# An attention kernel on one core: the stored image of the odd queries is dropped, and the even columns are masked after loading

## The chip, the core and the metric

The kernel runs on one core of a Trainium2 chip. Its engines are TensorE (PE, with its weight loads as PEld), VectorE (DVE), ScalarE (ACT), GpSimd (POOL) and SyncE (SP), which here only issues DMAs. The core has 16 DMA engines. Times are device microseconds of an execution; three executions of the kernel before are known, and one more that the profiler recorded.

## The reference

A macaron block on x of 16 sequences x 256 tokens x 128 channels, all float32: half an expert layer, attention, half an expert layer again. The change touches the attention alone:

```python
Q, K, V = (proj(Wq), proj(Wk), proj(Wv))          # 16 heads of 8
scores = jnp.einsum('bhqd,bhkd->bhqk', Q, K) / SCALE
rel_k = pek[idx]                                   # idx = clip(k - q, -128, 128) + 128
scores = scores + jnp.einsum('bhqd,qkd->bhqk', Q, rel_k) / SCALE
scores = jnp.where(causal[None, None], scores, -jnp.inf)
attn = jax.nn.softmax(scores, axis=-1)
out = jnp.einsum('bhqk,bhkd->bhqd', attn, V) + jnp.einsum('bhqk,qkd->bhqd', attn, rel_v)
return out.transpose(0, 2, 1, 3).reshape(b, s, D) @ Wo.T
```

Q and K are split into three bfloat16 parts each, whose products together give the float32 product.

## The kernel before, in words

The program runs expert_layer(0), attention() and expert_layer(1), each engine with its own instruction stream, tied by semaphores. The change lies in attention, which has two stages.

**Projections.** The tokens are taken as 8 pairs of sequences, 512 tokens each. A part i is the queries (even i) or the keys (odd i) of pair i // 2, so there are 16. TensorE projects part i, ScalarE rounds it to the first bfloat16 part (first_part, L785), VectorE subtracts (rest_of, L1451), ScalarE rounds the rest (second_part, L789), GpSimd subtracts again (third_part, L634) and, for queries, copies the odd columns of the three parts into a second, elsewhere zero image (L637). SP stores the part to query_parts or key_parts in memory (L459). There are two buffers of each kind, so first_part(i) waits from i = 4 on until the store of part i - 4 has landed (L784). From part 4 on SP puts two loads of the first pair behind each store (L467). In the same stage ScalarE copies the projected values out of PSUM (L814), two copies for every four parts.

**Pairs.** The relative scores of two queries, an even and an odd one, come out of one matmul: lanes 0 to 47 of q_st hold the parts of all queries, lanes 48 to 95 those of the odd ones, with zeros at the even ones, and the table rel_k has the difference of neighbouring rows there (L1101). q_two and k_two hold the plain queries and keys of two heads, for the ordinary scores (L1104). stacked (L342) lists the 18 loads that fill the three buffers for one pair: for three runs of lanes (24, 16 and 8) and two halves, one load each of q_st, q_two and k_two. The buffers exist twice; a pair's loads are issued in the pair before it.

A pair has 12 slots. In slot s TensorE computes the scores of slot s (L1101, L1104, twice), turns the maxima of slot s - 1 (L1119), subtracts those of slot s - 2 (L1127), and works off a piece of the outputs (L1158, L1168). VectorE takes the maxima (L1483, L1485, L1499 to L1502). ScalarE does Exp of slot s - 2 (L837), and in slots 0, 8, 9 and 10 reads a bank of outputs (read_heads, L844) ahead of it. TensorE's slot s waits for the Exp of slot s - 3. Ahead of its first pair TensorE waits for all 16 parts to be rounded, for the values and for the 18 loads (L1177); VectorE, ScalarE and SP wait for the last stores, because the part buffers lie under buffers of the pairs.

## Time and profile before

| | us |
|---|---|
| runs | 836.47, 838.86, 831.04 (median 836.47) |
| the profiled execution | 837.61, span 835.9 |
| mean granted TensorE clock | 0.823 |
| first scores of the first pair | 268.85 from the span's start |
| first maxima of the first pair | 272.09 |

In the profiled execution the first expert layer and its stores end near 194 us, the projections run from there to 269, the pairs to about 640, the output projection and the second expert layer to 836. A row of the trace gives the start, the duration, the engine, the line and what is written from what; in brackets stands how long the engine was idle before it, and what released it. The windows give the busy microseconds of each engine in a stretch, then the granted TensorE clock (1.00 is 2.4 GHz, 0.50 is 1.2 GHz), the busy share of the DMA engines and what they moved. Numbers of lines are those of the kernel before.

### The profile page before, as it was taken

The page shows a single profiled execution, that of the slowest core. Times are in us where ns is not written, and L with a number is a line of the kernel's source. Part 1 is how long each engine was busy: PE and PEld are TensorE (multiplying, and loading weights), DVE is VectorE, ACT ScalarE, POOL GpSimd, SP SyncE. Part 2 cuts the span into 40 slices and gives each one's busy share as a digit, 9 for nine tenths or more (in the row PEclk, how much of TensorE's full clock was granted, in tenths as well). Part 3 has the DMA queues.
Part 4 walks back from the last instruction along what each step waited for, and adds up shares of the span by engine and source line. Part 5 has one row for each costly group of instructions (what it writes and reads, how often), then busy time and mean ns, then how long its engine had stood idle before and what let it go on. Part 6 is the DMA issues. An engine that isn't in the chain of part 4 may idle for free.

```text
span 835.9 us, 24611 instructions
## 1 busy us (share of the span) xinstructions
PE 626.4 (75%) x10720; PEld 481.2 (58%) x10720; DVE 477.6 (57%) x1556; ACT 268.3 (32%) x390; POOL 263.7 (32%) x300
## 2 busy tenths in 40 slices
PE   6456996461755799899988999999878555998461
PEld 2233563350433688798877978889766233555331
DVE  7786231127731668686867676778769887322110
ACT  3651222141532233333332433333321472122120
POOL 2346768643444000000000000005130017768653
PEclk9655799785775579999999999999997755789786
DMA  8434223226398837466756455475352606223222
GB/s 213 131 109 121 49 33 43 32 24 160 115 229 244 131 48 118 66 108 78 110 75 99 81 97 83 88 99 125 83 116 68 201 21 183 62 33 39 36 26 20
DMA packets 104606, 79.32 MB, mean 95 GB/s; under 512 B 25753, under 2 KB 97586, under 8 KB 104370
## 3 DMA queue, kind: packets, MB, share of 16 engines
q1 hardware_dynamic: 91042, 62.78, 36.3%
q0 software_dynamic: 13440, 14.95, 10.8%
q8 instruction: 85, 1.39, 0.8%
q14 instruction: 23, 0.19, 0.1%
q10 hardware_dynamic: 16, 0.00, 0.0%
HBM read 50.64 MB, written 27.01 MB: 93 GB/s over the span
## 4 chain that ended last, share of the span: by engine, by line
PE 50%; DVE 18%; POOL 14%; issue 8%; DMA 6%; ACT 2%; SPq 1%; DVEq 0%; POOLq 0%; ACTq 0%
PE banks L1101 12%; PE banks L1168 7%; PE banks L1158 6%; PE banks L1127 6%; PE banks L1104 5%; POOL out_dram L604 5%; POOL x_mid L604 5%; DVE arena L1335 5%; PE banks L1030 3%; PE banks L1018 3%; DMA key_parts<-arena 3%; POOL arena L592 2%; DMA arena<-table,arena 2%; DVE arena L1483 2%; PE banks L1119 2%
## 5 line engine op out<-in xcount | busy, mean ns | idle before, releaser
L837 ACT ACTIVATE arena<-banks 128x1024 f32<-128x1024 f32 x96 | 101.5, 1057 | 194.8 <-PE banks L1127 194.8
L1483 DVE TRANSPOSE_TENSOR_REDUCE arena<-banks 128x32 f32<-128x1024 f32 x96 | 120.0, 1250 | 44.2 <-PE banks L1104 37.5
L1101 PE MATMUL banks<-arena 128*128 128x32 bf16 x3072 | 127.6, 194 | 12.5 <-DMA arena<-key_parts 5.1
L1101 PEld LDWEIGHTS banks<-arena 128*128 128x128 bf16 x3072 | 107.0, 101 | 35.3 <-issue 31.5
L770 ACT ACTIVATE arena<-banks,arena 128x512 f32<-128x512 f32 x64 | 44.0, 687 | 185.9 <-PE banks L1018 185.9
L652 POOL COPY arena<-arena 128x576 f32<-128x576 f32 x8 | 5.3, 666 | 286.3 <-PE banks L1158 283.4
L1104 PE MATMUL banks<-arena 96*128 96x64 bf16 x1536 | 81.4, 197 | 0.8 <-issue 0.8
L1030 PE MATMUL banks<-arena 128*128 128x128 f32 x512 | 70.6, 304 | 3.6 <-ACT arena L770 3.6
L1030 PEld LDWEIGHTS banks<-arena 128*128 128x128 f32 x512 | 68.7, 219 | 6.7 <-ACT arena L770 6.7
L592 POOL DMA_INDIRECT arena<-table,arena x64 | 62.0, 970 | 30.8 <-issue 18.9
L1018 PE MATMUL banks<-arena 128*128 128x512 f32 x128 | 68.8, 677 | 3.6 <-DVE arena L1416 3.6
L1127 PE MATMUL banks<-arena 128*128 128x64 bf16 x1536 | 64.9, 196 | 6.4 <-issue 4.3
L1127 PEld LDWEIGHTS banks<-arena 128*128 128x128 bf16 x1536 | 61.9, 100 | 8.9 <-issue 4.8
L1416 DVE TENSOR_SCALAR arena<-banks,arena 128x512 f32<-128x512 f32 x16 | 13.0, 810 | 93.4 <-PE banks L1009 93.4
L1168 PE MATMUL banks<-arena 128*32 128x128 f32 x1536 | 63.1, 302 | 1.7 <-issue 1.7
L1104 PEld LDWEIGHTS banks<-arena 96*128 96x128 bf16 x1536 | 62.5, 101 | 0.9 <-issue 0.9
L604 POOL DMA_INDIRECT out_dram<-arena x32 | 50.5, 1578 | 27.4 <-DVE arena L1404 16.5
L604 POOL DMA_INDIRECT x_mid<-arena x32 | 50.4, 1576 | 26.8 <-DVE arena L1404 15.8
L1158 PE MATMUL banks<-arena 128*9 128x128 f32 x1536 | 54.2, 281 | 3.1 <-DVE arena L1512 1.2
L1168 PEld LDWEIGHTS banks<-arena 128*32 128x32 f32 x1536 | 47.5, 112 | 5.4 <-issue 2.6
L1009 PE MATMUL banks<-arena 128*128 128x128 f32 x64 | 13.5, 347 | 43.4 <-DMA arena<-table,arena 43.3
L1018 PEld LDWEIGHTS banks<-arena 128*128 128x128 f32 x128 | 23.8, 213 | 38.1 <-ACT arena L770 21.1
(200 smaller groups left out, 927.7 us busy)
## 6 DMA issues: line engine op xcount, KB each, us to landing
query_parts<-arena SPq DMA_DIRECT2D x8, 768.0 KB, 5.4
arena<-query_parts SPq DMA_DIRECT2D x16, 384.0 KB
table<-arena SPq DMA_DIRECT2D x2, 2176.0 KB, 9.6
arena<-in_L_ffn_fc2s_dram SPq DMA_DIRECT2D x4, 1024.0 KB, 9.9
arena<-query_parts SPq DMA_DIRECT2D x16, 256.0 KB
arena<-query_parts SPq DMA_DIRECT2D x32, 128.0 KB
key_parts<-arena SPq DMA_DIRECT2D x8, 384.0 KB, 6.4
arena<-query_parts SPq DMA_DIRECT2D x16, 192.0 KB
```

The lines of the kernel that those rows point to most:

```text
L592: pool.indirect_dma_start(out=rows[:, s, :], out_offset=None, in_=table[n], in_offset=bass.IndirectOffsetOnAxis(ap=idx[:, s:s + 1], axis=0 ...
L604: pool.indirect_dma_start(out=total[n], out_offset=bass.IndirectOffsetOnAxis(ap=idx[:, s:s + 1], axis=0), in_=osb[:, e % 2, j, :], in_offs ...
L770: nc.scalar.activation(hT[:, e % 2, c, :], psum[:, H_B[k % 2], :], ACT.Gelu_apprx_tanh, bias=b1T[:, e * NC + c:e * NC + c + 1]).then_inc(s ...
L837: nc.scalar.activation(dst, psum[:, 2 * r:2 * r + 2, :].rearrange("p u (h n) -> p u h n", h=H), ACT.Exp, scale=HD ** -0.5).then_inc(s_prob, 1)
L1018: pe.matmul(psum[:, H_B[k % 2], :], w1T[:, e, P * c:P * c + P], yT[:, e % 2, :], start=True, stop=True).then_inc(s_h, 1)
L1030: last = pe.matmul(o, hT[:, e % 2, c, P * j:P * j + P], w2T[:, e, c, :], start=(c == 0), stop=(c == NC - 1))
L1101: pe.matmul(sc[:, :, 2 * a:2 * a + 2], rel_k[:, y:y + P], q_st[:, r, :, q0 + 2 * a:q0 + 2 * a + 2], start=(a == 0), stop=False, skip_group ...
L1104: last = pe.matmul(sc[:, 2 * g:2 * g + 2, :], k_two[0:96, r, g, L * b + P * kb:L * b + P * kb + P], q_two[0:96, r, g, :, q0:q0 + 32], star ...
L1127: last = pe.matmul(psum[:, 2 * (s % 3) + u, 64 * g:64 * g + 64], m_wts[:, s % 3, col:col + 1].to_broadcast([P, P]), eye2, start=False, sto ...
L1158: end = pe.matmul(psum[32 * j:32 * j + HD + 1, bank, P * u:P * u + P], v_pair[:, buffer, 2 * batch + kb, 4 * u + j, :], probs[:, blk, H * ...
L1168: end = pe.matmul(psum[32 * j:32 * j + 32, bank, P * u:P * u + P], rel_v[:, HD * x:HD * x + 32], probs[:, blk, :, q0:q0 + 4], start=(kb == ...
L1483: step(v.tensor_reduce(mp, psum[:, 2 * (s % 3):2 * (s % 3) + 2, :].rearrange("p u (h n) -> p (u h) n", n=32), AX.X, ALU.max, apply_transpo ...
```

## The change

The second image of the queries is no longer made or stored: query_parts holds three plain parts, GpSimd's copy and the clearing of the image are gone. All 96 lanes of q_st are loaded from the plain parts, and the even columns are then multiplied by a column keep, 1 in lanes 0 to 47 and 0 in lanes 48 to 95. For the first pair VectorE does heads 0 to 7 and ScalarE heads 8 to 15, ahead of the loop. For every later pair ScalarE does it in slots 6 to 11 of the pair before, 3, 3, 2, 2, 3 and 3 heads (table MASKED), and TensorE waits for it ahead of the pair (s_even). The part buffers are four of each kind. The first pair's loads are issued six behind each of the stores 3, 4 and 5, those of q_st first, and in each later pair q_st's come first too. The waits for the last stores ahead of the loop move into it: ScalarE's to slots 6 and 9 of the first pair, VectorE's is gone.

```diff
--- before.py
+++ after.py
         Q_PART = (0, 1, 2, 0, 1, 0)
         K_PART = (2, 1, 0, 1, 0, 0)
         RUNS = ((0, 3), (3, 5), (5, 6))
-        LOADS = 6 * len(RUNS)
+        LOADS, Q_LOADS = 4 * len(RUNS), 2 * len(RUNS)
+
+        MASKED = {6: (0, 3), 7: (3, 6), 8: (6, 8), 9: (8, 10), 10: (10, 13), 11: (13, 16)}
...
-        k_part = place(2 * 3 * 256, at_probs + 2 * NT * D)[0].bitcast(BF16).rearrange("p (r w n) -> p r w n", r=2, w=3)
-        QP = 3 * 512
-        q_part = place(2 * QP, at_pair)[0].bitcast(BF16).rearrange("p (r n) -> p r n", r=2)
+        k_part = place(4 * 3 * 256, at_probs + 2 * NT * D)[0].bitcast(BF16).rearrange("p (r w n) -> p r w n", r=4, w=3)
+        q_part = place(4 * 3 * 256, at_pair)[0].bitcast(BF16).rearrange("p (r w n) -> p r w n", r=4, w=3)
...
-        qs = nc.dram_tensor("query_parts", [2, 3, HD, H, TOK], BF16).ap()
+        qs = nc.dram_tensor("query_parts", [3, HD, H, TOK], BF16).ap()
...
-        def stacked(pr, r):
-
+        def of_pair(parts, pr):
+            return parts[:, :, :, PT * pr:PT * pr + PT]
+
+        def run_lanes():
             for a, b in RUNS:
                 for c in range(2):
-                    lanes = slice((TERMS * c + a) * HD, (TERMS * c + b) * HD)
-                    q = qs[c, 0:b - a, :, :, bass.ds(pr * PT, PT)].rearrange("w d h n -> (w d) h n")
-                    plain = qs[0, 0:b - a, :, c:H:2, bass.ds(pr * PT, PT)].rearrange("w d h n -> (w d) h n")
-                    k = ks[3 - (b - a):3, :, c:H:2, bass.ds(pr * PT, PT)].rearrange("w d h n -> (w d) h n")
-                    yield q_st[lanes, r, :, :], q
-                    yield q_two[lanes, r, :, c, :], plain
-                    yield k_two[lanes, r, :, :], k
+                    yield b - a, c, slice((TERMS * c + a) * HD, (TERMS * c + b) * HD)
+
+        def relative_queries(pr, r):
+
+            for n, c, lanes in run_lanes():
+                yield q_st[lanes, r, :, :], of_pair(qs, pr)[0:n].rearrange("w d h n -> (w d) h n")
+
+        def stacked(pr, r):
+
+            for n, c, lanes in run_lanes():
+                yield q_two[lanes, r, :, c, :], of_pair(qs, pr)[0:n, :, c:H:2].rearrange("w d h n -> (w d) h n")
+                yield k_two[lanes, r, :, :], of_pair(ks, pr)[3 - n:3, :, c:H:2].rearrange("w d h n -> (w d) h n")
+
+        def even_queries(r, a, b):
+
+            return q_st[0:96, r, a:b, 0:PT:2]
+
+        def parts_in_memory(engine, pr):
+
+            for i in (2 * pr, 2 * pr + 1):
+                engine.wait_ge(s_pst[i % 8], 16 * (i // 8 + 1))
+
+        def all_parts_stored(engine, of):
+            for i in of:
+                engine.wait_ge(s_pst[i], 16 * (2 * NP // 8))
...
-                return k_part[:, i // 2 % 2, 2 - w, :]
-            return q_part[:, i // 2 % 2, 512 * w:512 * w + 512]
...
+                return k_part[:, i // 2 % 4, 2 - w, :]
+            return q_part[:, i // 2 % 4, w, :]
...
+                queries, loads = list(relative_queries(0, 0)), list(stacked(0, 0))
                 for i in range(2 * NP):
                     sp.wait_ge(s_part, i + 1)
-                    if i % 2 == 0:
-                        dst = qs[:, :, :, :, PT * (i // 2):PT * (i // 2) + PT].rearrange("c w d h n -> (d h) (c w) n")
-                        src = q_part[:, i // 2 % 2, 0:2 * QP].rearrange("p (a n) -> p a n", n=512)
-                    else:
-                        dst = ks[:, :, :, PT * (i // 2):PT * (i // 2) + PT].rearrange("w d h n -> (d h) w n")
-                        src = k_part[:, i // 2 % 2]
-                    sp.dma_start(dst, src).then_inc(s_pst[i % 4], 16)
-
-                    if i == 4:
-                        for b in range(2):
-                            sp.wait_ge(s_pst[b], 16)
+                    part, src = (ks, k_part) if i % 2 else (qs, q_part)
+                    sp.dma_start(of_pair(part, i // 2).rearrange("w d h n -> (d h) w n"),
+                                 src[:, i // 2 % 4]).then_inc(s_pst[i % 8], 16)
+
+                    if i == 3:
+                        parts_in_memory(sp, 0)
                         sp.wait_ge(s_zero, 1)
-                    for _ in range(2):
-                        if i >= 4 and loads:
+                    for _ in range(6):
+                        if i >= 3 and queries:
+                            sp.dma_start(*queries.pop(0)).then_inc(s_qst[0], 16)
+                        elif i >= 3 and loads:
                             sp.dma_start(*loads.pop(0)).then_inc(s_first, 16)
...
-                    if first:
-                        for i in (2, 3):
-                            sp.wait_ge(s_pst[i], 16 * (NP // 2))
+                    queries = [] if last else list(relative_queries(pr + 1, 1 - r))
                     loads = [] if last else list(stacked(pr + 1, 1 - r))
+                    if not last:
+                        parts_in_memory(sp, pr + 1)
 
                     def load_in(slots):
                         for s in slots:
                             if loads:
                                 sp.wait_ge(s_score, NS * pr + s + 1)
                                 for _ in range(2):
-                                    sp.dma_start(*loads.pop(0)).then_inc(s_load[1 - r], 16)
+                                    if queries:
+                                        sp.dma_start(*queries.pop(0)).then_inc(s_qst[1 - r], 16)
+                                    else:
+                                        sp.dma_start(*loads.pop(0)).then_inc(s_load[1 - r], 16)
...
-                pool.memset(q_part.rearrange("p r n -> p (r n)").bitcast(F32), 0.0).then_inc(s_qz, 1)
+                step(pool.memset(keep, 1.0))
+                pool.affine_select(out=keep, in_=keep, compare_op=ALU.is_ge, fill=0.0, base=TERMS * HD - 1,
+                                   pattern=[[0, 1]], channel_multiplier=-1).then_inc(s_keep, 1)
...
-                    third = pool.tensor_tensor(part_of(i, 2), rest[:, i % 2, :], part_of(i, 1), ALU.subtract)
-                    if i % 2 == 0:
-                        step(third)
-                        third = pool.tensor_copy(odd_queries(i, 1), odd_queries(i, 0))
-                    third.then_inc(s_part, 1)
+                    pool.tensor_tensor(part_of(i, 2), rest[:, i % 2, :], part_of(i, 1), ALU.subtract).then_inc(s_part, 1)
...
                         pool.wait_ge(s_vr, NT // 4)
-                        for i in (0, 2):
-                            pool.wait_ge(s_pst[i], 16 * (NP // 2))
+                        all_parts_stored(pool, range(0, 8, 2))
...
-                    if i >= 4:
-                        act.wait_ge(s_pst[i % 4], 16 * (i // 4))
+                    if i >= 8:
+                        act.wait_ge(s_pst[i % 8], 16 * (i // 8))
                     nc.scalar.copy(part_of(i, 0), psum[:, 2 + i % 2, :]).then_inc(s_p1, 1)
...
-                act.wait_ge(s_qz, 1)
...
+                def mask_even(r, a, b):
+                    even = even_queries(r, a, b)
+                    return nc.scalar.activation(even, even, ACT.Identity, scale=keep[0:96])
...
+                        if first and s == 6:
+                            all_parts_stored(act, range(1, 8, 2))
+                        if first and s == 9:
+                            all_parts_stored(act, range(0, 8, 2))
...
-
-                for i in range(4):
-                    act.wait_ge(s_pst[i], 16 * (NP // 2))
+                        if s in MASKED and pr < NP - 1:
+                            if s == min(MASKED):
+                                act.wait_ge(s_qst[1 - r], 16 * Q_LOADS * ((pr + 1) // 2 + 1))
+                            i = mask_even(1 - r, *MASKED[s])
+                            if s == max(MASKED):
+                                i.then_inc(s_even, 1)
+
+                act.wait_ge(s_keep, 1)
+                act.wait_ge(s_qst[0], 16 * Q_LOADS)
+                mask_even(0, H // 2, H).then_inc(s_even, 1)
...
                         pe.wait_ge(s_load[r], 16 * LOADS * (k + r))
+                    pe.wait_ge(s_even, pr + 2)
...
-                for i in (0, 2):
-                    dve.wait_ge(s_pst[i], 16 * (NP // 2))
+                dve.wait_ge(s_keep, 1)
+                dve.wait_ge(s_qst[0], 16 * Q_LOADS)
+                even = even_queries(0, 0, H // 2)
+                v.tensor_scalar(even, even, keep[0:96], None, ALU.mult).then_inc(s_even, 1)
```

SP's queue in the projections, from the first store to the first load that belongs to the second pair. Before (3x512 are the parts of a pair of keys, 6x512 those of queries in both images; a load's shape is lanes x heads x tokens):

```order
L459 DMA query_parts<-arena 128x6x512
L459 DMA key_parts<-arena 128x3x512
L459 DMA query_parts<-arena 128x6x512
L459 DMA key_parts<-arena 128x3x512
L459 DMA query_parts<-arena 128x6x512
L467 DMA arena<-query_parts 24x16x512
L467 DMA arena<-query_parts 24x8x512
L459 DMA key_parts<-arena 128x3x512
L467 DMA arena<-key_parts 24x8x512
L467 DMA arena<-query_parts 24x16x512
L459 DMA query_parts<-arena 128x6x512
```

and of the changed kernel:

```order
L473 DMA query_parts<-arena 128x3x512
L473 DMA key_parts<-arena 128x3x512
L473 DMA query_parts<-arena 128x3x512
L473 DMA key_parts<-arena 128x3x512
L481 DMA arena<-query_parts 24x16x512 x2
L481 DMA arena<-query_parts 16x16x512 x2
L481 DMA arena<-query_parts 8x16x512 x2
L473 DMA query_parts<-arena 128x3x512
L483 DMA arena<-query_parts 24x8x512
L483 DMA arena<-key_parts 24x8x512
L483 DMA arena<-query_parts 24x8x512
L483 DMA arena<-key_parts 24x8x512
```

Two loads stood behind each store from the fifth on; now six stand behind the fourth, the fifth and the sixth store, and none behind the last ten.

ScalarE from slot 8 to the end of a pair and into the next. L837 and L852 are Exp, L844 and L863 read_heads, L857 the mask. Before:

```order
L844 COPY arena<-banks 128x512
L837 ACTIVATE arena<-banks 128x2x16x32
L844 COPY arena<-banks 128x512
L837 ACTIVATE arena<-banks 128x2x16x32
L844 COPY arena<-banks 128x512
L837 ACTIVATE arena<-banks 128x2x16x32 x2
L844 COPY arena<-banks 128x512
```

and of the changed kernel:

```order
L863 COPY arena<-banks 128x512
L852 ACTIVATE arena<-banks 128x2x16x32
L857 ACTIVATE arena<-arena 96x512
L863 COPY arena<-banks 128x512
L852 ACTIVATE arena<-banks 128x2x16x32
L857 ACTIVATE arena<-arena 96x512
L863 COPY arena<-banks 128x512
L852 ACTIVATE arena<-banks 128x2x16x32
L857 ACTIVATE arena<-arena 96x768
L852 ACTIVATE arena<-banks 128x2x16x32
L857 ACTIVATE arena<-arena 96x768
L863 COPY arena<-banks 128x512
```

Each of these Exps has a mask behind it; the last mask stands between the Exp of slot 9 and the read_heads that opens the next pair.

## Rows read from the trace of the kernel before

**Rows 1.** Windows: busy us of each engine, granted clock, DMA share, GB/s; middle pairs.

```profile
340.00:640.00 300.00, 278.47 (x7832) 248.39 (x7825) 223.33 (x557) 101.69 (x110) 25.80 (x46) 0.97 0.56 95
```

**Rows 2.** Chain of waits in order of time: start, us, what; end of the projections.

```profile
237.95 10.36 DMA key_parts<-arena
...
253.99 10.72 DMA key_parts<-arena
...
268.26 3.75 DMA query_parts<-arena
...
272.09 1.26 DVE arena L1483
```

**Rows 3.** Timeline of ScalarE in the projections.

```profile
222.21 0.58 ACT L785 CAST arena<-banks 128x512 bf16<-128x512 f32 x1 [0.32 <-DMA query_parts<-arena]
...
232.99 0.58 ACT L785 CAST arena<-banks 128x512 bf16<-128x512 f32 x1
...
264.79 0.58 ACT L785 CAST arena<-banks 128x512 bf16<-128x512 f32 x1 [2.28 <-DMA key_parts<-arena]
...
266.65 1.07 ACT L814 COPY arena<-banks 128x512 f32<-128x512 f32 x2
```

**Rows 4.** Timeline of SP's queue: start and us of issuing.

```profile
218.41 0.36 SPq L459 DMA_DIRECT2D query_parts<-arena  x1
...
228.81 0.36 SPq L459 DMA_DIRECT2D query_parts<-arena  x1
...
362.60 0.75 SPq L492 DMA_DIRECT2D arena<-key_parts  x1
```

**Rows 5.** Windows, columns as in rows 1: stores alone, then loads of the second pair.

```profile
220.00:222.00 2.00, 1.51 (x4) 0.30 (x2) 1.90 (x5) 1.59 (x3) 1.94 (x2) 1.00 1.01 344
...
282.00:290.00 8.00, 7.01 (x146) 6.25 (x144) 4.86 (x15) 2.11 (x2) 0.00 (x0) 0.50 0.99 130
290.00:300.00 10.00, 8.52 (x179) 7.45 (x176) 5.89 (x14) 3.16 (x3) 0.00 (x0) 0.50 0.71 79
```

**Rows 6.** The page's DMA issues: count, KB each, us to landing.

```profile
query_parts<-arena SPq DMA_DIRECT2D x8, 768.0 KB, 5.4
arena<-query_parts SPq DMA_DIRECT2D x16, 384.0 KB
```

**Rows 7.** Timeline of TensorE, first slots of the first pair.

```profile
268.85 0.66 PE L1101 MATMUL banks<-arena 128*128 128x32 bf16 x16 [5.11 <-DMA arena<-key_parts]
...
270.27 0.59 PE L1104 MATMUL banks<-arena 96*128 96x64 bf16 x8
...
276.73 1.06 PE L1127 MATMUL banks<-arena 128*128 128x64 bf16 x16
```

**Rows 8.** Timeline of GpSimd: the copy of the odd columns.

```profile
217.33 1.05 POOL L637 COPY arena<-arena 128x768 bf16<-128x768 bf16 x1
```

**Rows 9.** Groups by line and shape: count, busy us, mean ns of one.

```profile
L837 ACT ACTIVATE arena<-banks 128x1024 f32<-128x1024 f32 x96 | 101.5, 1057 | 194.8 <-PE banks L1127 194.8
L759 ACT ACTIVATE arena<-arena 128x128 f32<-128x128 f32 x64 | 27.0, 486 | 0.0
L837 ACT ACT_TABLE_LOAD x1 | 1.3, 1283 | 10.2 <-PE banks L1127 10.2
L745 ACT ACTIVATE arena<-arena 128x256 f32<-128x256 f32 x2 | 0.8, 418 | 1.5 <-DVE arena L1317 1.5
L1552 DVE TENSOR_TENSOR arena<-arena 128x1024 f32<-128x1024 f32 x4 | 4.9, 1226 | 0.1
```

**Rows 10.** Timeline of ScalarE: slots 9 and 11 of the third pair.

```profile
389.01 0.58 ACT L844 COPY arena<-banks 128x512 f32<-128x512 f32 x1 [0.70 <-PE banks L1158]
...
396.67 1.06 ACT L837 ACTIVATE arena<-banks 128x1024 f32<-128x1024 f32 x1 [2.08 <-PE banks L1127]
```

**Rows 11.** Timeline of TensorE: first scores of the fourth pair, the subtraction behind them.

```profile
398.29 0.66 PE L1101 MATMUL banks<-arena 128*128 128x32 bf16 x16
...
399.14 0.63 PE L1127 MATMUL banks<-arena 128*128 128x64 bf16 x16
```

More of the change, by code:

```diff
@@ L175, in macaron_block @@
         own_q = place(4)[0]
+        keep = place(1)[0]
         lane_i, lane_f = place(1)[0].bitcast(I32), place(1)[0]
@@ L250, in macaron_block @@
         s_pj, s_p1, s_p1r = sem("projection_ready"), sem("first_part_ready"), sem("rest_ready")
-        s_p2, s_part, s_pst = sem("second_part_ready"), sem("parts_ready"), [sem(f"parts_stored{i}") for i in range(4)]
+        s_p2, s_part, s_pst = sem("second_part_ready"), sem("parts_ready"), [sem(f"parts_stored{i}") for i in range(8)]
         s_vp, s_vr = sem("values_projected"), sem("values_read")
@@ L254, in macaron_block @@
         s_zero = sem("attention_buffers_cleared")
-        s_qz = sem("query_parts_cleared")
+        s_keep, s_even = sem("even_mask_ready"), sem("even_queries_cleared")
+        s_qst = [sem(f"relative_queries_loaded{i}") for i in range(2)]
         s_load = [sem(f"pair_loaded{i}") for i in range(2)]
@@ L389, in part_of @@
             if i % 2:
-                return k_part[:, i // 2 % 2, 2 - w, :]
-            return q_part[:, i // 2 % 2, 512 * w:512 * w + 512]
-        def odd_queries(i, c):
-            parts = q_part[:, i // 2 % 2, QP * c:QP * c + QP]
-            return parts.rearrange("p (n t) -> p n t", t=2)[:, :, 1]
+                return k_part[:, i // 2 % 4, 2 - w, :]
+            return q_part[:, i // 2 % 4, w, :]
         @block.sync
```

1 line of the change is left out of this document (removed).

## The prediction, made before the changed kernel had run

> **What bounds the kernel now.** I read the times first: the profiled execution took 837.6 us (span 835.9), the median of the three runs is 836.47. The windows then show where the change works: the projections (196 to 269 us), the first pair (269 to 314), the other seven pairs. In the pairs TensorE is busy 278 of 300 us, VectorE 223, ScalarE 102 [rows 1]: they are bound by TensorE, and ScalarE has room, so what counts there is only where TensorE would wait for the new masks.
>
> The chain of waits [rows 2] shows what ends the projections: from 238 to 272 us it is almost all DMA. Two stores of key parts stand in it with 10.4 and 10.7 us, and the last store of query parts releases VectorE at 272.0. ScalarE's timeline says the same from its side [rows 3]: first_part waits for the store that last used its buffer, briefly at part 4 (222.21), 2.3 us at part 15 (264.79). Look at SP's queue for the reason: the store issued at 237.95 lands 10.4 us later, since it stands behind six loads of the first pair and three stores.
>
> **A model of that queue.** A store of 768 KB issued alone at 218.41 lets ScalarE go at 222.21 [rows 3, 4]. Stores run at 344 GB/s where nothing else moves [rows 5], so 786 KB takes 2.29 us, and 1.5 us is left for start and landing; a store of 384 KB takes 1.14. The 18 loads of a pair are 2 x (384 + 256 + 128) KB for the relative queries and as much again for plain queries and keys, 3.15 MB in all [rows 6]. From 228.81 until TensorE starts on the last load (268.85, [rows 7]) the queue moved those and five stores of 768 and four of 384 KB, 5.5 MB or 16.0 us; 40.0 - 1.5 - 16.0 leaves 22.5 us for the loads, 140 GB/s. The loads of the second pair ran at 130 GB/s with the DMA engines 0.99 busy [rows 5], which agrees. Check: by these rates the store of 237.95 should finish at 228.81 + 11.2 (six loads) + 6.9 (its stores) + 1.5 = 248.4; it landed at 248.31.
>
> **The change, part by part.**
>
> *POOL.* Eight copies of 1.05 us [rows 8] and a memset go. The copy stands before each query store, so store 0 leaves at 217.4, not 218.4; stores 1, 2 and 3 move the same way, to 218.6, 221.1 and 222.25. Not on the path later.
>
> *The stores* of queries halve (8 x 384 KB less, 9.1 us of DMA). *Four buffers* of each kind: first_part(8) to first_part(15) now wait for stores 0 to 7, no longer for 4 to 11 and 8 to 15 in turn.
>
> *Where the loads stand.* Behind store 3 come six loads (1.57 MB, 11.2 us), store 4, six (1.05 MB, 7.5), store 5, six (0.52 MB, 3.7), then stores 6 and 7. SP issues a load in at most 0.8 us when the queue has room [rows 4], 14 us in all, so the queue does not run dry. Finish times, landing 1.5 later: store 3 at 223.4; six loads 234.6; store 4 235.8; six loads 243.3; store 5 244.4; last loads 248.2; store 6 249.3; store 7 250.4. The last constraint on the projections is store 7, landing at 251.95, with store 6 just ahead at 250.85. The loads themselves have landed by 249.7.
>
> *From there to the first scores.* Before, first_part(15) begins at 264.79 and the second copy of the values ends at 267.72, 2.93 us later [rows 3]; the same work now ends at 254.9. Then ScalarE's mask of 8 heads, 2048 even columns. Exp of 256 elements takes 418 ns and of 1024 takes 1057 [rows 9], 0.83 ns an element; the Identity of 128 elements with scale and bias from the arena takes 486, where the line of Exp gives 311, so such an operand costs 88 ns. The mask is 418 + 1792 x 0.832 + 88 = 2.0 us, 1.9 behind a running instruction (two copies of 585 ns take 1.07 together). TensorE starts at 256.8. VectorE's mask runs beside it: rest_of(15) ends 1.3 us after first_part(15) began, at 253.3, and 2048 elements at its slowest such row (1226 ns for 1024 [rows 9]) take 2.5, until 255.8. If ScalarE were early, this would be next.
>
> *The first maxima.* Before, VectorE's wait for the stores let it go at 272.09; that wait is gone. Slot 0 of scores took 2.0 us, 268.85 to 270.86 [rows 7]; now 256.8 to 258.9. From there the first pair runs as before, paced by the chain through VectorE. **Gain: 272.1 - 258.9 = 13.2 us.** The remaining eight stores drain by 260 and are waited for in slots 6 and 9, some 20 us on: nothing.
>
> *The masks in the pairs.* Four of 768 elements (418 + 512 x 0.832 + 88 = 0.93 us) and two of 512 (0.72) per pair, 5.2 us of ScalarE in 42: room there is. In slots 8 to 10 the gap between Exp and the next copy is 0.70 us [rows 10], so a copy slips by under 0.1, and 0.8 us of slack follows. The place that costs is the end of slot 11: the mask follows Exp, and TensorE's next pair waits for it. Exp starts at 396.67; with the mask overlapping by 0.09 it is done 1.90 later, 398.57, and 0.05 for the release gives 398.62. TensorE began its next pair at 398.29 [rows 10, 11]. **Loss: 0.33 us x 7 boundaries = 2.3 us**. Bounds: 0 if TensorE's queue catches up, 0.6 each (4.2) if the weight loads stop too.
> ScalarE: Activation LUTs of the Trainium skill ("Rules for kernel authors") would multiply on VectorE, up to about three times faster in bf16. By that rule the boundary would cost nothing and the sum would be 2.3 us better; the trace has VectorE busy 74% of that stretch and in the chain of each slot, ScalarE 34%, so I keep the sum for ScalarE.
>
> *Order of the loads in a pair.* Queries first; after slots 0 to 2 their 1.57 MB are issued, 11.2 us of DMA, landed some 5 slots (17 us) in; ScalarE asks in slot 6. Bytes up to any slot are nearly as before. Zero; if they were late, Exp would be late by as much. Wait for stores before a pair's loads: long done.
>
> *Sum:* -13.2 + 2.3 = -10.9: 837.6 becomes 826.7 for the profiled execution, which stands 1.1 above the median; **825.6** against 836.47.
>
> **Rivals.**
>
> *The engines pace the projections (0.17).* If store 6 and 7 slip past the loads, first_part(15) comes when the arithmetic is ready. From first_part(4) to first_part(8), with a buffer wait of 0.3 us only, are 10.8 us [rows 3], and the later groups have less to do: it would begin near 246.5, 5.5 us earlier, total 820. For it: that sixteen DMA engines behave as one queue is an assumption. Against: the store of 237.95 waited for everything ahead of it.
>
> *The loads go slower in one piece (0.15).* If all 3.15 MB move at the 102 GB/s of the stretch from 282 to 300 (130 then 79 GB/s, [rows 5]), that is 30.8 us for 22.5, and TensorE starts 8.3 us later: -4.9 + 2.3, 834.
>
> *The masks cost per element what that Identity row shows (0.06), the case on the other side.* 486 ns / 128 is 3.8 ns, a mask of 768 then 2.9 us. TensorE would wait 2.3 us at each boundary (16), and the mask ahead of the loop takes 7.8 instead of 1.9 (6): -13.2 + 22 = +9, 845. It turns slower from 2.0 us a mask. Against: the Exp rows have 0.83 ns an element.
>
> *Each mask brings a table load (0.03).* Identity between Exps; a load is 1.28 us [rows 9]. Two per masked slot would put 2.6 us in front of TensorE at every boundary, 18 us, 843. Against: the 64 Identity rows stand between copies with no load of their own, and the built program has none.
>
> *TensorE is at full clock when the first pair starts (0.05).* It is granted 0.50 there now [rows 5]. The trace has it idle 5.1 us before the first scores [rows 7]. At 1.00 the 16 matmuls of a subtraction take 0.63 us for 1.06 [rows 7, 11]; with the scores behind them some 0.7 a slot in the first 8 slots, 5.5 in all: 820. Against: it still waits from the end of the projections, 249, until 256.8, longer than before.
> TensorE: Matmul & The Clock Gate (Part 1: The HAM clock gate) has the clock go up only where TensorE has lately been busy. By that rule this case needs the idle time to vanish; here it grows.
>
> **Numbers.** Forecast 0.54. Its own range: the queue model within 2 us, boundaries 0 to 4.2, runs that spread from 831 to 839, so 821 to 831. To hold 8 in 10 with the neighbours at 820 and 834: 819 to 834. About 1%, 8.4 us, is what can be told from no change; the line is at 828.1. Faster by more: most of the forecast (0.42), the two cases at 820 (0.21), 0.02 of the slow loads: 0.65. Slower by more: 0.09 from the mask cases. The rest, 0.26, within 1%.
>
> **What would show it.** Right: first scores at 256 to 258, no VectorE wait for a store; first_part(14) and (15) released by stores at 251 and 252; masks 0.93 and 0.72 us; TensorE idle about 0.3 us before slot 0 of each pair; pair length 42 us otherwise. Wrong: first scores later than 261, or a pair longer by over 1 us.

## The result, and the profile of the changed kernel

The changed kernel takes 845.76 us (median of 4 runs, 844.98 to 849.31); the kernel before, run beside it, 837.62 (831.04 to 838.86). The ratio is 1.010, with a 95% interval of 1.0052 to 1.0148: about 1% slower. The forecast was 825.6, its range 819 to 834, so the prediction was wrong, and on the wrong side. The profiled execution took 846.5 us, with a span of 844.8 (before: 837.6 and 835.9).

Two points in VectorE's timeline cut the program in three: the first maxima of the first pair, and the reciprocal of the sums, behind the last pair. The fourth column adds up TensorE's idle time between them that no recorded event ends ("<-issue").

| | first scores | first maxima | from there to the reciprocal | TensorE idle, "issue" |
|---|---|---|---|---|
| before | 268.85 | 272.09 | 318.6 | 12.2 |
| changed | 265.35 | 267.38 | 332.3 | 28.7 |
| difference | -3.5 | -4.7 | +13.7 | +16.5 |
| predicted | -12.1 | -13.2 | +2.3 | +2.3 |

The gain at the head came in at a third of its size, and the pairs lost six times what was forecast. These columns come from one profiled execution of each kernel, and executions of one kernel spread by 4 to 17 us, so they show where the time goes; what an edit is worth is taken from the medians and ratios.

**The head.** The chain of waits of the changed kernel (start, us, what) still ends the projections with a store:

```profile
245.56 12.35 DMA query_parts<-arena
...
262.75 2.46 ACT arena L857
```

[rows 2] had three such stores, of 10.4, 10.7 and 3.8 us. SP's queue, and what first_part of ScalarE (L801) waited for:

```profile
218.50 0.36 SPq L473 DMA_DIRECT2D query_parts<-arena  x1
...
227.70 0.39 SPq L473 DMA_DIRECT2D query_parts<-arena  x1
...
237.52 1.06 SPq L473 DMA_DIRECT2D key_parts<-arena  x1
...
245.56 0.88 SPq L473 DMA_DIRECT2D query_parts<-arena  x1
```

```profile
242.64 0.59 ACT L801 CAST arena<-banks 128x512 bf16<-128x512 f32 x1 [0.41 <-DMA query_parts<-arena]
251.97 0.59 ACT L801 CAST arena<-banks 128x512 bf16<-128x512 f32 x1 [8.75 <-DMA key_parts<-arena]
...
257.98 0.59 ACT L801 CAST arena<-banks 128x512 bf16<-128x512 f32 x1 [4.91 <-DMA query_parts<-arena]
...
261.68 1.07 ACT L829 COPY arena<-banks 128x512 f32<-128x512 f32 x2
262.64 2.57 ACT L857 ACTIVATE arena<-arena 96x2048 bf16<-96x2048 bf16 x1
```

Stores 4, 5 and 6 let ScalarE go at 242.6, 252.0 and 258.0, with parts 12, 13 and 14. The prediction's queue had them at 237.3, 245.9 and 250.85. The wait that [rows 3] show with 2.28 us at part 15 is 8.75 and 4.91 us here. Most of the delay came at once, between store 3 (issued at 222.56) and store 4 (227.70). The page's DMA issues have, in the last column, the us from issue to landing:

```profile
key_parts<-arena SPq DMA_DIRECT2D x1, 384.0 KB, 2.8
query_parts<-arena SPq DMA_DIRECT2D x1, 384.0 KB, 14.9
```

They landed at 225.4 and 242.6. Of the 17.2 us between them 1.1 are the store itself, by the prediction's own rate, and 16.1 the six query loads, for which it had 11.2. The windows (columns as in [rows 1]) say how fast all the traffic moved:

```profile
224.00:244.00 20.00, 14.03 (x64) 7.95 (x64) 13.76 (x44) 12.45 (x24) 9.22 (x8) 1.00 0.97 151
232.00:234.00 2.00, 0.68 (x2) 0.00 (x0) 1.89 (x7) 1.31 (x3) 0.68 (x1) 1.00 0.90 94
234.00:236.00 2.00, 1.27 (x8) 0.84 (x8) 2.00 (x8) 0.03 (x1) 0.00 (x0) 1.00 0.90 85
```

The slowest stretch, 85 to 94 GB/s with the DMA engines 0.90 busy, comes where by its place in the queue the end of the six loads stands, those of 16 and 8 lanes. The kernel before moved 230 GB/s from 230 to 250:

```profile
230.00:250.00 20.00, 11.55 (x46) 6.20 (x45) 7.86 (x18) 7.28 (x15) 7.58 (x8) 0.81 1.04 230
```

The two rates are not for the same work: four stores landed in that stretch, 2.36 MB, and one here, of 0.39, and stores alone move at 344 [rows 5]. The loads' own rate comes from the landings: about 98 GB/s for these six.

Nor did the 16 DMA engines work as one queue. When store 6 landed, at 257.9, 7.00 MB had been moved since the first store, where 5.90 MB stood in the queue up to and with store 6: 1.1 MB issued behind it had gone ahead of its last piece. In the kernel before this surplus was at most 0.65 MB.

**The pairs.** The middle 300 us, against [rows 1]:

```profile
340.00:640.00 300.00, 269.94 (x7743) 241.69 (x7741) 212.22 (x532) 131.38 (x143) 24.74 (x44) 0.97 0.52 91
```

TensorE is busy 8.5 us less of the 300, VectorE 11 less; ScalarE 30 more, with the masks. Over the whole stretch from the first maxima to the reciprocal, changed kernel first:

```profile
267.38:599.73 332.35, 298.91 (x8402) 267.07 (x8399) 230.47 (x591) 146.25 (x157) 16.26 (x28) 0.93 0.53 87
272.09:590.70 318.61, 297.94 (x8379) 265.39 (x8380) 230.59 (x590) 110.14 (x116) 16.92 (x29) 0.93 0.58 92
```

TensorE's busy time is the same within 1 us and its granted clock is 0.93 in both, so neither more work nor a lower clock makes the pairs longer, but idle time of TensorE. The chain has, within the pairs, long pieces that no recorded wait explains, and TensorE's timeline has them as idle time:

```profile
327.71 3.52 issue
...
373.56 3.91 issue
```

```profile
331.23 0.45 PE L1198 MATMUL banks<-arena 128*32 128x128 f32 x5 [3.52 <-issue]
...
356.09 0.66 PE L1131 MATMUL banks<-arena 128*128 128x32 bf16 x16 [0.50 <-issue]
```

There are two kinds. The row at 356.09 is the start of a pair, behind the mask: 0.50 us, seven times, 3.5 us in all. The row at 331.23 is not: it lies in the middle of a group of matmuls, while the loads of the next pair move. The windows there:

```profile
329.00:331.00 2.00, 0.00 (x0) 0.00 (x0) 0.00 (x0) 0.00 (x0) 0.00 (x0) 1.00 0.84 154
...
333.00:335.00 2.00, 2.00 (x47) 1.84 (x48) 1.14 (x4) 1.06 (x1) 0.00 (x0) 0.50 0.15 28
```

No engine works from 329 to 331; VectorE and ScalarE wait for TensorE there, by their own rows (4.39 and 6.49 us). The DMA engines are 0.84 busy, and from 333 to 335, once TensorE is back, its granted clock is 0.50 (1.2 GHz). The kernel before has such stops too: its waits of the weight loads (waiting <- releaser: us, count, longest), and then those of the changed kernel, from 275 to 580:

```profile
PEld banks L1101 <- issue: 24.1, 83, 2.3
```

```profile
PEld banks L1131 <- issue: 31.2, 83, 3.2
...
PEld banks L1198 <- issue: 10.3, 3, 4.2
...
PEld banks L1134 <- issue: 7.4, 3, 4.7
```

The masks themselves, in the groups (count | busy us, mean ns of one):

```profile
L857 ACT ACTIVATE arena<-arena 96x768 bf16<-96x768 bf16 x28 | 32.3, 1154 | 0.0
L857 ACT ACTIVATE arena<-arena 96x512 bf16<-96x512 bf16 x14 | 12.0, 861 | 0.0
```

The prediction had 930 and 720 ns.

### The profile page after: what moved, and what is told of

Read it like the earlier page. It is cut to its first block, busy times and chain, and to the rows that moved or that the text cites. A ratio compares the mean times of both kernels' runs of the same rounds, so it can differ in the third digit from the quotient of the medians.

```text
span 844.8 us, 24653 instructions
## 1 busy us (share of the span) xinstructions
PE 623.3 (74%) x10720; PEld 481.6 (57%) x10720; DVE 478.8 (57%) x1557; ACT 307.7 (36%) x433; POOL 253.6 (30%) x293
## 4 chain that ended last, share of the span: by engine, by line
PE 50%; DVE 18%; POOL 13%; issue 9%; DMA 5%; ACT 2%; SPq 1%; DVEq 0%; POOLq 0%; ACTq 0%
PE banks L1131 12%; PE banks L1198 7%; PE banks L1157 6%; PE banks L1134 6%; PE banks L1188 6%; POOL out_dram L623 5%; POOL x_mid L623 5%; DVE arena L1366 5%; PE banks L1060 3%; PE banks L1048 3%; POOL arena L611 2%; DMA arena<-table,arena 2%; PE banks L1149 2%; DVE arena L1514 2%; DMA query_parts<-arena 1%
## 5 line engine op out<-in xcount | busy, mean ns | idle before, releaser
L852 ACT ACTIVATE arena<-banks 128x1024 f32<-128x1024 f32 x96 | 101.6, 1058 | 199.5 <-PE banks L1157 199.5
L1514 DVE TRANSPOSE_TENSOR_REDUCE arena<-banks 128x32 f32<-128x1024 f32 x96 | 120.0, 1250 | 46.1 <-PE banks L1134 45.2
L1060 PE MATMUL banks<-arena 128*128 128x128 f32 x512 | 70.5, 303 | 3.6 <-ACT arena L786 3.6
L1060 PEld LDWEIGHTS banks<-arena 128*128 128x128 f32 x512 | 68.6, 219 | 6.7 <-ACT arena L786 6.7
L1198 PE MATMUL banks<-arena 128*32 128x128 f32 x1536 | 65.3, 309 | 9.3 <-issue 9.3
L611 POOL DMA_INDIRECT arena<-table,arena x64 | 62.1, 970 | 30.8 <-issue 18.9
L1188 PE MATMUL banks<-arena 128*9 128x128 f32 x1536 | 51.8, 274 | 2.6 <-DVE arena L1543 1.2
L1530 DVE TENSOR_REDUCE arena<-banks 32x8 f32<-32x64 f32 (+1 forms) x96 | 20.1, 209 | 54.3 <-PE banks L1149 54.3
L857 ACT ACTIVATE arena<-arena 96x768 bf16<-96x768 bf16 (+2 forms) x43 | 46.9, 1091 | 0.0
```

Of the source, the lines that this page charges most:

```text
L611: pool.indirect_dma_start(out=rows[:, s, :], out_offset=None, in_=table[n], in_offset=bass.IndirectOffsetOnAxis(ap=idx[:, s:s + 1], axis=0 ...
L852: nc.scalar.activation(dst, psum[:, 2 * r:2 * r + 2, :].rearrange("p u (h n) -> p u h n", h=H), ACT.Exp, scale=HD ** -0.5).then_inc(s_prob, 1)
L857: return nc.scalar.activation(even, even, ACT.Identity, scale=keep[0:96])
L1060: last = pe.matmul(o, hT[:, e % 2, c, P * j:P * j + P], w2T[:, e, c, :], start=(c == 0), stop=(c == NC - 1))
L1188: end = pe.matmul(psum[32 * j:32 * j + HD + 1, bank, P * u:P * u + P], v_pair[:, buffer, 2 * batch + kb, 4 * u + j, :], probs[:, blk, H * ...
L1198: end = pe.matmul(psum[32 * j:32 * j + 32, bank, P * u:P * u + P], rel_v[:, HD * x:HD * x + 32], probs[:, blk, :, q0:q0 + 4], start=(kb == ...
```

## The experiments

Three things were to be told apart: the order of the loads inside a pair (queries first, costed at zero), the masks on ScalarE, and the place of the first pair's loads among the stores. Medians of "before" are those of the runs on the same chip.

### The order alone, on the old kernel

```
 loads = [] if last else list(stacked(pr + 1, 1 - r))
+loads = loads[0::3] + [x for i, x in enumerate(loads) if i % 3]
```

> The kernel before with one edit: in every pair the six loads of q_st for the next pair are issued first (slots 0 to 2), as in the change; no masks, two part buffers, the odd image kept. Theory A (the pairs got longer because the six loads of q_st in a row hold up TensorE's own instruction stream; the stops without a releaser at 327 to 331 and 373 to 377 us of the changed kernel): the pairs take 8 to 10 us longer than in the kernel before, stops of 3 to 4 us in slots 4 or 5, ratio to the kernel before 1.010 to 1.012. Theory B (the masks on ScalarE make the pairs longer): no difference, within 2 us of the kernel before.

849.66 us against 839.71, ratio 1.010 (1.0065 to 1.0135). The first maxima moved by 0.7 us only (272.80); the pairs take 328.7 us for 318.6, and TensorE's stops without a releaser 24.2 for 12.2. One of them, and the windows before, in and after it:

```profile
337.71 0.45 PE L1169 MATMUL banks<-arena 128*32 128x128 f32 x5 [3.78 <-issue]
```

```profile
322.00:324.00 2.00, 2.00 (x61) 1.70 (x57) 1.89 (x5) 0.54 (x1) 0.00 (x0) 1.00 0.89 159
...
334.00:336.00 2.00, 0.00 (x0) 0.00 (x0) 0.77 (x2) 0.00 (x0) 0.00 (x0) 1.00 0.84 111
...
338.00:340.00 2.00, 2.00 (x45) 1.84 (x41) 0.52 (x3) 0.00 (x0) 0.00 (x0) 0.65 0.55 111
```

The same kind of stop as in the changed kernel, with no mask and no new store in the program. Reordering loads that nobody waits for costs the old kernel 1%.

### The changed kernel, its query loads one a slot

```
-for _ in range(2):
-    if queries:
+for n in range(2):
+    if queries and n == 0:
...
+MASKED = {7: (0, 4), 8: (4, 7), 9: (7, 10), 10: (10, 13), 11: (13, 16)}
```

> The changed kernel, but in the pairs each slot's two loads are one of q_st and one of the others (q_st in slots 0 to 5), and the masks move to slots 7 to 11 (4, 3, 3, 3, 3 heads) so that they still find their queries. Theory A: the long stops go, 8 to 10 us less than the changed kernel, about 836. Theory B: as the changed kernel, 845 to 847, or slower since the masks stand closer together.

845.43 against 839.71, ratio 1.0059 (1.0033 to 1.0085), where the change has 1.010. The two ratios are 0.4% apart, 3.4 us, which is within their intervals; the 836 of theory A did not come, and the stops are still there, 30.8 us. So "six query loads in a row" is not by itself what costs. In this order the 16-lane query loads still go out before the 24-lane loads of plain queries and keys have all gone.

### The changed kernel without the masks of the pairs

```
-if s in MASKED and pr < NP - 1:
+if False:
```

The masks ahead of the second to eighth pair are left out; TensorE waits for the query loads instead.

> The changed kernel without the masks of the pairs (the even columns of q_st stay unmasked from the second pair on), TensorE waits for the loads alone. Theory A: only the 0.5 us at each of the 7 pair starts goes, 3.5 us less, about 842. Theory B: the whole of the 13.7 us by which the pairs got longer goes, less the clock's part, about 832.

841.92 against 839.71, ratio 1.0029 (0.9985 to 1.0072). Without masks the pair starts have no wait of 0.50 us, but the pairs still take 326.2 us, 7.6 more than before. The masks are worth 0.7% of the time, about 6 us with an uncertainty of nearly as much, of which 3.5 are the waits at the pair starts. TensorE's idle time without a releaser is 20.2 us, 8.5 less than with the masks: beyond the waits at the pair starts the other stops are 5 us shorter in this trace.

### The changed kernel, first loads two per store

```
-    for _ in range(6):
+    for _ in range(2):
```

Behind each store from the fourth on go two loads of the first pair, not six behind three.

> The changed kernel, but the first pair's loads are issued two behind each store from store 3 on, as before the change, not six. Theory C (loads that stand in one piece move at 105 GB/s, among stores at 140, so the stores the projections wait for land late): stores 6 and 7 land 6 to 8 us sooner, but the loads end later, first scores at 259 to 262 for 265.3, total 3 to 6 us less than the changed kernel. Theory D (loads cost the same wherever they stand): the first scores stay within 1 us of 265.3, since the same bytes come first or the loads themselves are then waited for.

839.36 against 839.71, ratio 0.9998 (0.9965 to 1.003): 1.0% better than the change. The order of the first pair's loads is that of the change, only their places differ. TensorE's first scores and the window of the loads:

```profile
257.99 0.66 PE L1131 MATMUL banks<-arena 128*128 128x32 bf16 x16 [10.69 <-DMA arena<-key_parts]
```

```profile
224.00:244.00 20.00, 16.39 (x61) 8.88 (x61) 13.01 (x40) 13.50 (x26) 9.28 (x8) 0.83 1.02 186
```

186 GB/s where the change had 151, with more stores in the window. The landings compare like with like; store 3 (issued at 221.12) and store 6 (230.85), between which the same six query loads go out with two stores among them:

```profile
key_parts<-arena SPq DMA_DIRECT2D x1, 384.0 KB, 2.7
query_parts<-arena SPq DMA_DIRECT2D x1, 384.0 KB, 9.5
```

From 223.8 to 240.3 are 16.5 us; less three stores at 1.14 the six loads took 13.1, for 16.1 in one piece. Two later runs below with the same places have 13.8 and 13.4, and four with six loads in a row 15.5 to 16.5. The last first_part starts at 246.2, not 259.0, and from there the loads end the wait, no store. The first maxima are at 260.0, 12.1 earlier than before, of which 1.4 are a first store that left earlier in this execution (217.03 for 218.41); the pairs take 327.6.

### No masks, and the old order

```
+mixed = []
+for j in range(len(queries)):
+    mixed += [(queries[j], s_qst[1 - r]), (loads[2 * j], s_load[1 - r]), (loads[2 * j + 1], s_load[1 - r])]
```

The kernel without masks in the pairs (again left out), with query, plain and key loads in turn as in the old kernel.

> The changed kernel without the masks of the pairs (even columns of q_st unmasked from the second pair on, as in the run without masks) and with the loads of the pairs in the old order, queries, plain queries and keys in turn. Against the run without masks it changes the order alone. Theory A (the order sets TensorE's stops): from the first maxima to the reciprocal of the sums 318 to 320 us, as before the change, where the run without masks took 326; ratio to the kernel before 0.993 to 0.997. Theory B (something else in the pairs costs the rest, or the stops fall as they fall): 325 to 328, ratio 1.00 to 1.005.

832.25 against 839.89, ratio 0.9925 (0.9887 to 0.9963). With the queries first the same kernel had 1.0029: the order costs 1.04%, 8.7 us, here too. The pairs take 317.8 us, for 318.6 before, and the stops are 14.3 us.

### Masks on GpSimd

```
+pool.wait_ge(s_qst[1 - r], 16 * Q_LOADS * ((pr + 1) // 2 + 1))
+even = even_queries(1 - r, 0, H)
+pool.tensor_scalar(even, even, keep[0:96], None, ALU.mult).then_inc(s_even, 1)
```

Two loads per store, the old order (its last query load one slot earlier), and one mask a pair on GpSimd, which is idle there.

> The changed kernel with the first pair's loads two behind each store from store 3 on, the loads of the pairs in the old order (save that the last q_st load comes one slot earlier), and the masks of a pair as one instruction on GpSimd, which waits for the six q_st loads and is idle there. Theory A: first scores at 258, the pairs as before the change, no wait of TensorE for the mask if GpSimd takes under 12 us for 4096 elements: 12 us less than the kernel before, ratio 0.985 to 0.99. Rival: GpSimd is slow (3.8 ns an element as in its float row, 15.6 us) or slows VectorE: TensorE waits at each pair start, ratio 1.0 or more.

899.97 against 839.89, ratio 1.072 (1.0637 to 1.0803). The timelines of GpSimd and VectorE tell why:

```profile
340.82 0.16 DVE L1539 CAST arena<-arena 64x8 bf16<-64x8 f32 x1
...
344.18 11.67 POOL L675 TENSOR_SCALAR arena<-arena 96x4096 bf16<-96x4096 bf16 x1 [41.48 <-DMA arena<-query_parts]
344.35 11.52 DVE L1539 CAST arena<-arena 64x8 bf16<-64x8 f32 x1
```

A cast of 8 columns that takes 0.16 us takes 11.52 while GpSimd multiplies, and ends with it (355.87 and 355.85). TensorE's waits from 275 to 650:

```profile
PE banks L1156 <- DVE arena L1523: 66.4, 11, 11.2
```

Nearly all of the loss is that: the pairs take 397.2 us, 74 more than in the last experiment below, which has the same loads.

### Masks on VectorE

```
 partial_maxima(s, pr)
+if s in MASKED and pr < NP - 1:
...
+    i = v.tensor_scalar(part, part, keep[0:96], None, ALU.mult)
```

> The changed kernel with the masks of the pairs on VectorE behind the maxima of slots 6 to 11, not on ScalarE. VectorE took 1.64 us for 2048 such elements ahead of the pairs, so about 0.65 us for 768. If the place at the pair's end is what the masks cost: the 0.5 us at 7 pair starts goes, 842 to 845 where the changed kernel has 845.8. Rival: VectorE is in the chain of every slot, and each mask delays the weights of the maxima: 3 to 10 us slower than the changed kernel.

849.56 against 839.89, ratio 1.0097 (1.005 to 1.0144), as the change had (1.010). The mask is faster, the place worse; VectorE's group, and TensorE at a pair's start:

```profile
L1564 DVE TENSOR_SCALAR arena<-arena 96x768 bf16<-96x768 bf16 x28 | 17.3, 619 | 0.0
```

```profile
352.12 0.66 PE L1131 MATMUL banks<-arena 128*128 128x32 bf16 x16 [1.18 <-issue]
```

619 ns for 1154, and still TensorE waits 1.18 us for 0.50, seven times, which fits the last mask's place behind VectorE's maxima of the last slot.

### The old kernel without the loads of the pairs

```
-loads = [] if last else list(stacked(pr + 1, 1 - r))
+loads = list(stacked(1, 1)) if first else []
```

The loads of the third and later pairs are left out; those pairs compute on the data of the first two.

> The kernel before, with the loads of the third pair and all later ones left out (those pairs compute on the first two pairs' data). If the loads are what holds up TensorE's own stream, its stops without a releaser vanish from the third pair on: of 12.2 us in all less than 2 are left, and 10 to 14 us are gained with the clock's part, ratio 0.984 to 0.988. If the stops come from elsewhere, they stay.

819.66 against 839.89, ratio 0.9782 (0.9715 to 0.985). The pairs take 297.9 us for 318.6, and of the 12.2 us of stops 1.1 are left. The gain, 2.2%, is more than the 10 to 14 us expected. The weight loads have as many short waits as before, where they were 83 with 24.1 us; what is gone is the long ones, 0.8 us at most for 2.3. From 275 to 580:

```profile
PEld banks L1101 <- issue: 21.3, 86, 0.8
```

So the loads of the pairs, for which no row shows TensorE waiting, cost the old kernel some 20 us: about half as stops; in what form the rest, the run does not tell apart. The clock has a part in it: its mean over the pairs is 0.964, for 0.934 before.

### Two orders by width, on the old kernel

The widths are the heads' 24, 16 and 8 lanes. Narrow ones first, all kinds in turn:

```
+loads = loads[12:18] + loads[6:12] + loads[0:6]
```

> The kernel before with the loads of the pairs in the order 8 lanes, 16 lanes, 24 lanes (within a width as before). If it is narrow loads brought forward that cause TensorE's stops: worse than with the q_st loads first, stops of over 24 us in all, ratio 1.01 to 1.02. If it is the six q_st loads in a row or the bytes asked for early: the fewest bytes are asked for early here, so as before or better, ratio 0.99 to 1.0.

843.60 against 837.66, ratio 1.0053 (1.0017 to 1.0088). And wide ones first, but within each width the queries ahead:

```
+loads = [loads[6 * g + j] for g in range(len(loads) // 6) for j in (0, 3, 1, 2, 4, 5)]
```

> The kernel before with the loads of the pairs in the old order of widths (24, 16, 8 lanes), but within a width the two q_st loads first, so that as many bytes are asked for early as the change asks. If narrow loads brought forward cause the stops: as before, 12 us of stops, ratio 1.000 within 0.004. If the bytes asked for in slots 0 and 1 cause them: 1.005 to 1.012.

838.31 against 837.66, ratio 1.000 (0.996 to 1.0039). Within each width, queries first costs nothing that can be told, though it asks for as many bytes early as the change does: the bytes asked for early are not the cause. Narrow loads ahead of wide ones cost 0.5%.

The account by widths is not complete, though. Narrow first was expected to be worse than the change's order (1.01 to 1.02, stops of over 24 us); it has half the loss, and 19.6 us of stops. For queries first by width 12 us of stops were expected, and its trace has 18.4. The traced executions took 6 and 8 us more than the medians of their kernels, so their stops can't be set against the 12.2 of before. What the times show is that the order of the loads matters, that the change's order costs 1.0% and narrow first 0.5%; why the change's order costs more than narrow first stays open.

### The pieces put together

```
-    for _ in range(6):
+    for _ in range(2):
...
+mixed.insert(13, mixed.pop(15))
...
+MASKED = {8: (0, 4), 9: (4, 8), 10: (8, 14), 11: (14, 16)}
```

The changed kernel with two loads per store, the old order (the last query load issued one slot earlier), and masks on ScalarE in the last four slots, the last one short.

> The changed kernel with both orders of loads taken back (first pair: two behind each store from store 3 on; pairs: queries, plain queries and keys in turn, save that the last q_st load comes one slot earlier), and the masks on ScalarE in slots 8 to 11, 4, 4, 6 and 2 heads, so that the last, ahead of TensorE's next pair, is short. Theory A (the change loses by the order of its loads, the rest of it gains): first scores at 258, pairs 318 to 321 us, TensorE waits 0.2 us at a pair's start; 828 to 830, ratio to the kernel before 0.986 to 0.991. Rival: the masks of 4 and 6 heads delay the reading of the head outputs or the last queries come late, 1 us a pair, ratio 0.995 to 1.0.

829.52 against 837.66, ratio 0.9918 (0.9889 to 0.9948): faster than both kernels. First maxima 259.5, pairs 322.9 (318 to 321 was expected), stops 19.9: more than the 12.2 of before and the 14.3 without masks. ScalarE at the end of a pair, and TensorE behind it:

```profile
338.38 2.02 ACT L860 ACTIVATE arena<-arena 96x1536 bf16<-96x1536 bf16 x1
...
341.52 0.86 ACT L860 ACTIVATE arena<-arena 96x512 bf16<-96x512 bf16 x1
```

```profile
342.48 0.65 PE L1134 MATMUL banks<-arena 128*128 128x32 bf16 x16 [0.22 <-issue]
```

With 512 elements in the last slot instead of 768, TensorE waits 0.22 us, not 0.50.

## Why the prediction was wrong

**What held.** The windows and the chain had named the right place: the projections ended on stores behind loads. With loads and stores in turn the head gives nearly the time that was forecast, 12.1 us in the fourth experiment for 13.2, but by another path: the last first_part starts at 246.2, about where the rival "the engines pace the projections" had it (246.5), and TensorE then waits for the loads until 257.99. That the two numbers lie close is luck. The waits for stores in VectorE are gone. The mask of VectorE ahead of the first pair (1.64 us from 261.04) is hidden beside ScalarE's. The clock at the first pair stayed at 0.50, no table load came with the masks, and TensorE's wait at the pair starts is there.

**"22.5 us for the loads, 140 GB/s", in "A model of that queue".** This step failed, and with it 8.5 of the 13.2 us of gain. The rate was worked out from a stretch in which stores stood between the loads, and was then used for eighteen loads in three pieces. From 228 to 257 the model had too little time for them: store 6 landed 7.1 us later than forecast, 4.9 of them in the first piece (16.1 us for six loads, for 11.2). ScalarE, which was to need 2.93 us from the last first_part to the second value copy, needed 3.8 (it waited 1.06 us for VectorE), and its mask took 2.57 us, not 1.9 to 2.0. The three, 7.0, 0.8 and 0.6, with 0.1 to the first matmul, are the 8.5 us by which the first scores (265.35) missed 256.8. The rival "the loads go slower in one piece" had 102 GB/s and 8.3 us; it was the right one for the head, with 0.15. Only its total, 834, missed, as it shared the other error.

Why loads in one piece go slower the runs don't settle. The landings show that they do: the same six loads take 16.1 us in one piece and 13.1 with two stores among them; the other 1.9 of the 4.9 us lie in these loads themselves, for which the mean of all eighteen was too fast. That a store lands only when its last piece does, with up to 1.1 MB of later loads moved ahead of it, belongs to the same step, "sixteen DMA engines behave as one queue", which the prediction had called an assumption.

The size of this gain differs between executions. From the first store to the first maxima the old queue has 53.7 us in the trace of before (52.5 to 53.7 in five traces), six loads behind a store 48.9 (46.1 to 49.6 in five), two loads behind a store 42.5 to 43.7 (in three).

**"Order of the loads in a pair … Zero".** This is the larger miss. Its reason, that the bytes up to any slot are nearly as before and that nobody asks for them early, held: no wait on a load appeared. The cost has another form: TensorE stops in the middle of its program while loads move. Order alone costs 1.0%, 8.5 to 10 us, on the old kernel, and 8.7 on the one without masks; taking the loads away removes the stops. The two orders by width exclude the bytes asked for early as the reason, and show narrow loads ahead of wide ones as a part of it; the whole of it they don't explain. The prediction never asked what the stops of 12.2 us in the kernel before were; a row "<-issue" in the middle of a group of matmuls was the question to ask.

What stops TensorE is not shown by an experiment, but the traces point at one thing. They have a DMA queue of its own for instructions, here in the changed kernel (packets, MB, share of 16 engines):

```profile
q8 instruction: 85, 1.39, 0.8%
```

In the changed kernel a packet of 16 KB began on it at 327.65, 7.85 us after the one before it, and took 1.83 us; TensorE went on 1.75 us after its end. It is so at every stop: the twelve traces with loads have, between 272 and 600 us and apart from the waits at pair starts, 88 stops of over 1 us, and each ends 1.2 to 2.4 us after the end of such a packet. A moment taken at random would lie there about one time in four, as the packets follow each other at some 5 us. With the loads left out they follow at 4.5 us, take 1.15 us on average for 1.27, and no stop is over 1 us. That TensorE waits there for its next instructions, which come late behind loads, fits all of this; no run varied it alone.

**"Store 0 leaves at 217.4, not 218.4".** Not a miss of the step, but of the start: third_part(0) on GpSimd began at 217.30, for 216.10 before, and the store followed it by 1.2 us, for 2.3 before. So the copy's microsecond is gained, and this execution began the stage 1.2 us later.

**"Loss: 0.33 us x 7 boundaries = 2.3 us".** Right mechanism, too small. The mask was costed with Exp's 0.83 ns an element, read from f32 rows. The mask of bf16 in the even columns takes (1154 - 861) / 256 = 1.14 ns an element, so 1154 ns and not 930, and the wait is 0.50 us, 3.5 in all, within the bounds of 0 and 4.2. By medians the masks cost about 6 us. Where the other 2.5 are is not shown; the trace without masks has 5 us less of stops away from the pair starts.
ScalarE: Activation LUTs of the Trainium skill ("What ACT_TABLE_LOAD costs") gives 0.833 ns an element for f32 and bf16 alike; the measured 1.14 decides here, for a tile read and written in every second column. Multiplying on VectorE, as the page's rules have it, was to be 2.3 us better: 619 ns a mask bears out the speed, 849.56 us for the kernel does not bear out the gain.

**The sum.** Head -4.7, order +9 to +10, masks +4 to +6: +8 to +11. Measured: +8.1 between the medians. Neither missed step turns the sign alone: of the forecast -10.9, the head's 8.5 leave -2.4 and the order's 9.5 leave -1.4. Together they do, with the masks' 1.7 to 3.7 on top, and both concern the same thing: where loads stand.

## What to carry to other kernels

A DMA rate read from a stretch of mixed traffic holds for that mixture only: before moving loads together, look for a stretch with such loads alone, and keep few of them ahead of a store that something waits for. Loads that nobody waits for are not free: when TensorE's rows have idle time "<-issue" beside busy DMA engines, the order of the loads can be part of the price. Here no order tried was better than the one with wide loads first. What is added between the last operation of a stage and the first of the next should be the shortest piece, whichever engine does it.

## What the runs showed of the hardware

- ScalarE's activation on bf16 at a step of two columns: 861 ns for 512 elements, 1154 for 768, 2566 for 2048, 1.1 ns for each further element; Exp from f32 takes 0.83 [rows 9]. VectorE's multiplication of the same tiles: 548 and 619 ns, 1.64 us for 2048.
- VectorE can be shut out while GpSimd works: the 64x8 cast of 0.16 us took 11.52 beside a multiplication of 11.67 on GpSimd. SBUF — State Buffer of the Trainium skill ("SBUF: two separate sides") calls the port pair of the two an exclusive lock, held for a whole instruction; the trace agrees for VectorE behind GpSimd, with 11.5 us of a single cast.
- Six loads in one piece (24, 16 and 8 lanes, 1.57 MB) moved at 98 GB/s, 85 to 94 in their slowest stretch at a DMA share of 0.90; with two stores among them at 120. Stores alone reach 344 [rows 5].
- TensorE can stand still for 1 to 5 us with no semaphore to explain it, and the others behind it. After the stop of 3.5 us its granted clock fell to 0.50 (in the window 333 to 335). The loads beside it cause nearly all such stops: 12.2 us with them, 1.1 without. All 88 stops of over 1 us ended 1.2 to 2.4 us behind a packet on the instruction queue.
